# Unread matmuls in TensorE's pauses: the first batch, the last rows, the routing and the first expert tile of a ViT block

## The chip, the core and the metric

The program runs on one NeuronCore of one Trainium2 chip. The metric is the device time of one launch in microseconds. TensorE does the matmuls and runs at one of two granted clocks, 1.2 or 2.4 GHz; the profile gives the granted clock as a fraction (0.50 and 1.00). VectorE (DVE), ScalarE (ACT) and GpSimd (POOL) do the elementwise work, SyncE (SP) issues most DMAs. PSUM has eight banks of 128 x 512 float32; TensorE writes only there.

## The reference

The input is 8 images of 5 x 128 x 128. All is float32.

```
tokens = patchify(x, 8)                          # 8 x 256 rows of 320
h = layernorm(tokens @ W) * gamma                # rows of 256
h = concat(cls_tok, h)                           # 257 rows per image
h = h + attention(layernorm(h))                  # 16 heads of 16, rotary, softmax, w_out, b_out
xn = layernorm(layernorm(h)) * gamma + beta
probs = softmax(xn @ router_w.T / 1.5);  w, idx = top_k(probs, 2)
y = sum over the 2 experts of w * (silu(xn @ W1[e]) @ W2[e])     # 8 experts, 256 -> 1024 -> 256
h = h + (y + layernorm(h))
```

The kernel computes only the two chosen experts of each row, so it sorts the 2056 rows (twice each) into 40 tiles of 128 rows, each tile of one expert.

## The kernel before

Each engine has its own program (the blocks `sync`, `gpsimd`, `scalar`, `vector`, `tensor`), and semaphores tie them together. The order of the work on every engine is written out by hand.

**Start.** The images are turned by TensorE into columns (`x_turned0`, 12 groups of transposes), image by image projected (`project_u`), normed, turned (`turn_z`) and projected to q, k and v (`project(j, "q")`, `project(j, "k")`, `project_v(j)`). `turn_setup` transposes constants; `cls_scores(j)` makes the scores of the class token. On DVE `set_up` copies the constants from PSUM and counts `setup_dve` up to 6.

**Attention loop.** A loop over `k` from 0 to 80 follows; `k = 8 * i + s` is step `s` of image `i`. In step `k` TensorE first runs `scores`: 4 matmuls of one quarter of the heads into `s_ps`, whose maximum DVE then takes (`maximum`, L1010), and, 7 steps behind (`LAG`), 4 matmuls into `st_ps` that ACT exponentiates. `scores(k)` waits for `maximum(k - 1)`, since both use the one `s_ps`. Then, by step, TensorE runs `weigh` (the product with v), `turn_max`, `out_project(i)`, `turn_xn(i)`, `logits(i)`, and the projections of later images. In the first image (`k` below 7) there is no `st_ps` work and no `weigh`. For the last image the steps are placed by the lists in `plan`: `out_project(7)` at `k` = 73, `turn_xn(6)` at 73, `logits(6)` at 75, `turn_xn(7)` at 76, `logits(7)` at 77. Before `turn_xn` TensorE waits for ACT's `xn` (L803), before `logits` for ACT's copy of the transposed rows (L771).

**Routing.** DVE finds the two largest logits of each row (rows of images 0 to 4 earlier, the rest after `k` = 80), TensorE ranks them with triangular matmuls (`rank_group`), and DVE computes each row's place. 34 bfloat16 matmuls into bank 2 then sum one-hot matrices to the list of rows (`list_ready`), and 34 into bank 7 to the list of weights (`wlist_ready`). The first list gives POOL the rows to gather (`gid`). Meanwhile SP's queue brings the last ten 1 MB blocks of expert weights; DVE and TensorE wait for them before the first tile.

**Tiles.** A tile is `turn_g` (transpose the gathered rows), ACT's copy `xgt` (L918), `gemm1` (16 matmuls, two banks), Silu on ACT, and `gemm2` (8 matmuls). DVE copies the expert's W1 ahead (L1363). From tile 1 on, TensorE interleaves `gemm1(t)`, `turn_g(t + 1)` and `gemm2(t - 1)`.

All matmuls and the change's go through the helper `mm` (L1406). One float32 `mm` appears as two MATMUL and two LDWEIGHTS records, a bfloat16 one and a transpose as one of each.

Of the kernel before, what the change touches and what calls it, by code (L numbers as in the profile page):

```python
# [18 lines left out]
NP_ = GRID * GRID  # L19
# [111 lines left out]
def vit_block(nc, x, cls_tok, tok_w, tok_gamma, w_qkv, w_out, b_out, f_gamma, f_beta, router_w, w1, w2,  # L131
# [24 lines left out]
    with ctx:  # L156

        keep = Region(base[0])
        eye = keep.add("eye", [P, P])
        trib = keep.add("trib", [P, P], BF16)  # L160
        onesb = keep.add("onesb", [P, P], BF16)
        tab = keep.add("tab", [P, T_END])
# [142 lines left out]
        bank = [s_ps[:, 0:BANK], s_ps[:, BANK:], st_ps[:, 0:BANK], st_ps[:, BANK:],  # L305
                o_ps[0][:, :], o_ps[1][:, :], m_ps[0][:, :], m_ps[1][:, :]]
# [17 lines left out]
        setup_ready, setup_act, setup_dve = sem("setup_ready"), sem("setup_act"), sem("setup_dve")  # L324
# [66 lines left out]
        def due(what, k):  # L391
            return DUE.get((what, k))


        def has(j):
            return 0 <= j < B
# [1007 lines left out]
        def _(pe):  # L1404
            def mm(out_, lhs, rhs, start, stop):
                return pe.matmul(out_, lhs, rhs, start=start, stop=stop)  # L1406
# [110 lines left out]
            def turn_z(j):  # L1517
                m, full = use_bank("zt", j)
                pe.wait_ge(z_ready, 2 * j + 2)
                for t in range(2):  # L1520
                    for kk in range(KC):
                        c0 = kk * NP_ + t * P
                        last = pe.transpose(m[:, c0:c0 + P], z[:, t, kk * P:(kk + 1) * P], eye[:, :])  # L1523
                last.then_inc(full, 1)
# [29 lines left out]
            def out_project(i):  # L1554
                m, full = use_bank("op", i)
                pe.wait_ge(oc_ready, 2 * i + 2)
                for t in range(2):
                    for c in range(KC):
                        last = mm(m[:, t * D:(t + 1) * D], oc[:, i % 2, c, t * P:(t + 1) * P], wo_t[:, c, :], c == 0, c == KC - 1)
                last.then_inc(full, 1)  # L1560
# [17 lines left out]
            def cls_select():  # L1578
# [5 lines left out]
                        last = mm(m[:, c0:c0 + 4], om[:, half, c * P:(c + 1) * P], tab[:, T_SEL:T_SEL + 4], True, True)  # L1584
                last.then_inc(full, 1)

            def rank_group(n):
                t0, t1 = GROUPS[n]
                nt = t1 - t0
                ranks = bank[2 if n == 0 else 0][:, 0:E * nt]  # L1590
                pe.wait_ge(mask_ready, n + 1)
                mm(ranks, trib[:, :], mask[n][:, :, 1:nt + 1], True, False)
                pe.wait_ge(scan_ready, n + 1)
                last = mm(ranks, onesb[:, :], above[n][:, :, 0:nt], False, True)
                if n == 1:
                    last = mm(bank[1][:, 0:E], onesb[:, :], above[n][:, :, nt], True, True)
                last.then_inc(rank_ready, 1)
# [54 lines left out]
            turn_setup()  # L1652
            project_v(0)
            turn_z(1)
            pe.wait_ge(setup_dve, 2)
            pe.wait_ge(cls_set, CLS_SETS)
            cls_scores(0)
            for k in range(LAST):
                i, s = divmod(k, 8)
                n, nt = k, k - LAG  # L1660
                if k == 4:
                    pe.wait_ge(setup_dve, 6)
                    for kk in range(KC):
                        last = mm(bank[3][:, 0:E], oq[:, 0, kk * P:(kk + 1) * P], r_turn[:, kk, :], kk == 0, kk == KC - 1)
                    last.then_inc(setup_ready, 1)
                if k == LAG:
                    pe.wait_ge(setup_dve, 7)
                if k == 8 * B:
                    turn_max(B - 1, 1)
                scores(n if 0 <= n < 8 * B else None, nt if 0 <= nt < 8 * B else None)  # L1670
                for gr in range(4):
                    if due(f"weigh{gr}", k) is not None:
                        weigh(due(f"weigh{gr}", k), gr)
                if s == 0:
                    if has(i - 1) and k < 8 * B:
                        turn_max(i - 1, 1)
                    if has(i + 1):
                        project(i + 1, "q")
                if s == 1 and has(i + 2):
                    project_u(i + 2)  # L1680
                if k < 72 and due("xnt", k) is not None:
                    turn_xn(due("xnt", k))
                if s == 2 and has(i + 1):
                    project(i + 1, "k")
                if k == AT_SEL:
                    cls_select()
                if s == 4 and has(i):
                    turn_max(i, 0)
                if k == AT_RANK:
                    rank_group(0)  # L1690
                if due("op", k) is not None:
                    out_project(due("op", k))
                if k >= 72 and due("xnt", k) is not None:
                    turn_xn(due("xnt", k))
                if due("lg", k) is not None:
                    logits(due("lg", k))
                if k == AT_OP:
                    m, full = use_bank("c_op", 0)
                    taken(pe, "c_sel", 0)
                    for c in range(KC):  # L1700
                        last = mm(m[0:B, 0:D], occ[:, c, :], wo_t[:, c, :], c == 0, c == KC - 1)
                    last.then_inc(full, 1)
                if k == AT_BASE:
                    m, full = use_bank("c_xnt", 0)
                    pe.wait_ge(cu2_ready, 1)
                    for kk in range(KC):
                        last = pe.transpose(m[:, kk * B:(kk + 1) * B], xnc[:, kk * P:(kk + 1) * P], eye[0:B, 0:B])
                    last.then_inc(full, 1)
                if k == AT_CLG:
                    m, full = use_bank("c_lg", 0)  # L1710
                    taken(pe, "c_xnt", 0)
                    for kk in range(KC):
                        last = mm(m[0:B, 0:E], xntc[:, kk, :], r_t[:, kk, :], kk == 0, kk == KC - 1)
                    last.then_inc(full, 1)
                if s == 6 and has(i + 1):
                    project_v(i + 1)
                if s == 7:
                    if has(i + 1):
                        cls_scores(i + 1)
                    if has(i + 2):  # L1720
                        turn_z(i + 2)
                if k == AT_TURN:
                    m, full = use_bank("c_turn", 0)
                    pe.wait_ge(c_prob, 2)
                    for t in range(2):
                        pe.transpose(m[:, t * P:(t + 1) * P], pcq[:, t * P:(t + 1) * P], eye[:, :])
                    pe.transpose(m[0:1, 2 * P:3 * P], pcq[:, NP_:NTOK], eye[:, :]).then_inc(full, 1)
                if k == AT_PV:
                    cls_weigh()

            rank_group(1)

            oh_order = [17 * k + t for n in range(2) for k in range(2) for t in range(*GROUPS[n])]
            oh_start = {17 * k + GROUPS[n][0]: 2 * n + k + 1 for n in range(2) for k in range(2)}
# [2 lines left out]
            for c in iv_order:  # L1737
                if c in oh_start:
                    pe.wait_ge(oh_ready, oh_start[c])
                if c // 17 not in got:  # L1740
# [3 lines left out]
                last = mm(bank[2][:, 0:2 * SLOTS], ohp[:, c, :], vals[:, c, 0:2, :].rearrange("p v s -> p (v s)"),  # L1744
                          c == iv_order[0], c == iv_order[-1])
            last.then_inc(list_ready, 1)
            for c in range(34):
                if c % 17 == 0:
                    pe.wait_ge(wv_ready, c // 17 + 1)
                last = mm(bank[7][:, 0:3 * SLOTS], ohp[:, c, :], vals[:, c, 2:5, :].rearrange("p v s -> p (v s)"), c == 0, c == 33)  # L1750
            last.then_inc(wlist_ready, 1)

            def turn_g(t, par):
                wait(pe, xg_in[par], 8 * (t - par) + 16)
                wait(pe, xgt_ready, t)
                for k in range(KC):
                    last = pe.transpose(bank[4][:, k * P:(k + 1) * P], xg[:, par, k * P:(k + 1) * P], eye[:, :])  # L1757
                last.then_inc(x_turned, 1)

            def gemm1(t, par):  # L1760

                wait(pe, xgt_ready, t + 1)
                wait(pe, w1_ready, KC * (t + 1))
                for half in range(2):
                    wait(pe, silu_done, 2 * t - 3 + half)
                    for c in range(4):
                        for k in range(KC):
                            f0 = (half * 4 + c) * P
                            last = mm(bank[2 * par + half][:, c * P:(c + 1) * P], w1c[:, par, k, f0:f0 + P],
                                      xgt[:, par, k, :], k == 0, k == KC - 1)  # L1770
                    last.then_inc(g1_ready, 1)
# [14 lines left out]
            pe.wait_ge(w_mid_in, 16 * len(MID))  # L1786
            pe.wait_ge(w_late_in, 16 * (E + MID.start))
            turn_g(0, 0)
            gemm1(0, 0)
            turn_g(1, 1)  # L1790

# [30 lines left out]
```

## Time and profile before

| what | value |
|---|---|
| runs | 615.25, 617.95, 621.65 us; median 617.95 |
| profiled execution | 623.14 us, of which span 621.2 us |
| TensorE busy (matmul) | 561.6 us, 90% of the span |
| DVE, POOL, ACT busy | 301.2, 256.2, 231.1 us |
| mean granted TensorE clock | 0.946 |
| DMA | 37.81 MB, 400 GB/s in the slices around 300 us, near idle for most of the rest |

The span runs from the first to the last instruction; the profiled execution lasted 1.9 us longer. In the page's table of 40 slices each slice is 15.5 us; a busy digit of 9 is 90% or more. The chain of waits is the list of the work that ended last, followed back from the end: time that stands in it is time that the kernel's end waited for.

### The profile page before, as it was taken

How to read it: one execution, taken by the hardware profiler on the slowest of the kernel's cores; microseconds unless marked ns; L12 is line 12 of the kernel's file. 1: busy time of each engine (PE TensorE's matmuls, PEld its weight loads, DVE VectorE, ACT ScalarE, POOL GpSimd, SP SyncE). 2: the span in 40 equal slices, each digit the busy share in tenths (PEclk: the TensorE clock that was granted, in tenths of full speed). 3: DMA queues.
4: the chain of work that ended last, by engine and by line, in shares of the span. 5: the costliest groups of instructions: out<-in, count | busy, mean ns of one | idle time of the engine just before them, and what ended most of it. 6: DMA issues, size and time to landing. Idle time of an engine off the chain costs nothing.

```text
span 621.2 us, 12889 instructions
## 1 busy us (share of the span) xinstructions
PE 561.6 (90%) x4610; PEld 458.4 (74%) x4611; DVE 301.2 (48%) x639; ACT 231.1 (37%) x386; POOL 256.2 (41%) x349
## 2 busy tenths in 40 slices
PE   2888999999999998896269999999999999999993
PEld 2765666676766665464169999999999999999993
DVE  7576486877787877826861222222222222222210
ACT  2522354656665656624212222222222222222220
POOL 3365264456445530114022444444444444444421
PEclk9988799999999999967569999999999999999998
DMA  9600000000001023448921222222222222222221
GB/s 225 195 2 2 3 3 3 3 20 18 20 22 35 22 87 89 121 136 310 400 69 35 35 34 34 41 34 42 34 34 34 36 40 34 42 34 34 34 22 21
DMA packets 27090, 37.81 MB, mean 61 GB/s; under 512 B 2712, under 2 KB 22960, under 8 KB 27056
## 3 DMA queue, kind: packets, MB, share of 16 engines
q1 hardware_dynamic: 17136, 24.14, 11.8%
q0 software_dynamic: 7680, 10.49, 10.7%
q10 hardware_dynamic: 2240, 2.70, 1.5%
q8 instruction: 24, 0.39, 0.3%
q14 instruction: 10, 0.08, 0.0%
HBM read 27.48 MB, written 9.58 MB: 60 GB/s over the span
## 4 chain that ended last, share of the span: by engine, by line
PE 81%; DVE 11%; issue 3%; ACT 2%; ACTq 1%; POOLq 0%; SPq 0%; POOL 0%; DMA 0%; DVEq 0%
PE m_ps L1406 25%; PE s_ps L1406 22%; PE o_ps L1406 17%; PE st_ps L1406 13%; DVE mx L1010 3%; PE o_ps L1757 1%; ACTq L471 1%; PE m_ps L1605 1%; ACT xt L736 1%; DVE vals L1354 1%; DVE ot L1036 1%; PE m_ps L1523 1%; PE m_ps L1514 1%; DVE h L1050 1%; DVE oc L1043 1%
## 5 line engine op out<-in xcount | busy, mean ns | idle before, releaser
L1010 DVE TENSOR_REDUCE mx<-s_ps 128x4 f32<-128x1024 f32 x64 | 77.9, 1217 | 51.2 <-PE s_ps L1406 51.1
L698 POOL DMA_INDIRECT out<-yb,s_idx x34 | 65.8, 1935 | 85.8 <-DVE yb L1368 85.8
L791 ACT ACTIVATE pt<-st_ps 128x1024 f32<-128x1024 f32 x60 | 61.5, 1024 | 62.0 <-PE st_ps L1406 62.0
L1406 PE MATMUL s_ps<-kr,qm 32*128 32x256 f32 x512 | 76.4, 418 | 8.4 <-DVE mx L1010 8.3
L1406 PEld LDWEIGHTS s_ps<-xgt,w1c 128*128 128x128 f32 x640 | 76.4, 196 | 2.3 <-ACT xgt L918 1.4
L1406 PE MATMUL s_ps<-xgt,w1c 128*128 128x128 f32 x640 | 76.7, 279 | 1.0 <-ACT xgt L918 1.0
L1406 PEld LDWEIGHTS st_ps<-xgt,w1c 128*128 128x128 f32 x640 | 74.5, 192 | 2.4 <-ACT xgt L918 1.4
L1406 PE MATMUL st_ps<-xgt,w1c 128*128 128x128 f32 x640 | 74.8, 275 | 1.2 <-ACT xgt L918 1.2
L1406 PE MATMUL m_ps<-w_sb,ht 128*128 x320 | 72.4, 379 | 0.0
L1406 PE MATMUL o_ps<-w_sb,ht 128*128 x320 | 72.4, 379 | 0.0
L1406 PE MATMUL st_ps<-qm,km 32*128 32x256 f32 x480 | 69.6, 408 | 0.0
L1406 PEld LDWEIGHTS s_ps<-kr,qm 32*128 32x128 f32 x512 | 45.7, 192 | 31.3 <-DVE mx L1010 18.2
L1363 DVE COPY w1c<-w_sb 128x1024 f32 x80 | 52.1, 694 | 26.3 <-issue 22.8
L1406 PEld LDWEIGHTS o_ps<-w_sb,ht 128*128 128x128 f32 x320 | 59.3, 190 | 7.3
L1406 PEld LDWEIGHTS m_ps<-w_sb,ht 128*128 128x128 f32 x320 | 59.2, 190 | 7.2
L926 ACT ACTIVATE ht<-st_ps 128x512 f32<-128x512 f32 x40 | 23.9, 598 | 108.4 <-PE st_ps L1406 108.4
L926 ACT ACTIVATE ht<-s_ps 128x512 f32<-128x512 f32 x40 | 23.9, 597 | 106.9 <-PE s_ps L1406 106.9
L1368 DVE TENSOR_SCALAR yb<-m_ps,lwt 128x256 f32<-128x256 f32 x20 | 9.7, 483 | 101.3 <-PE m_ps L1406 101.3
L1368 DVE TENSOR_SCALAR yb<-o_ps,lwt 128x256 f32<-128x256 f32 x20 | 9.7, 484 | 94.8 <-PE o_ps L1406 94.8
L620 POOL TENSOR_TENSOR turned<-turned,sin 128x512 f32<-128x512 f32 x14 | 19.1, 1365 | 68.7 <-DVE qr L1001 40.9
L686 POOL DMA_INDIRECT xg<-xn_rows,g_idx x34 | 34.3, 1009 | 26.9 <-POOL g_idx L685 26.9
L1406 PEld LDWEIGHTS st_ps<-qm,km 32*128 32x128 f32 x480 | 42.0, 188 | 1.1 <-issue 0.8
(280 smaller groups left out, 812.0 us busy)
## 6 DMA issues: line engine op xcount, KB each, us to landing
w_sb<-w SPq DMA_DIRECT2D x16, 1024.0 KB, 8.7
out<-h SPq DMA_DIRECT2D x6, 256.0 KB, 2.6
xn_rows<-xn SPq DMA_DIRECT2D x6, 256.0 KB, 4.8
xin<-x SPq DMA_DIRECT2D x8, 128.0 KB, 4.5
xin<-x ACTq DMA_DIRECT2D x8, 128.0 KB, 5.4
wq_raw<-w_qkv SPq DMA_DIRECT2D x1, 768.0 KB, 7.4
xg<-xn_rows,g_idx POOLq DMA_INDIRECT x34, 2.8
out<-yb,s_idx POOLq DMA_INDIRECT x34, 4.1
```

The source lines that it names most:

```text
L471: eng.dma_start(xin[b:P:B, c0:c1, :, :, :].rearrange("p c r w q -> p c (r w q)"), x[b, c0:c1].rearrange("c (h r) w -> h c (r w)", r=PATCH) ...
L620: step.done(pool.tensor_tensor(out=turned[:, which, :, :], in0=turned[:, which, :, :], in1=sin[:, :].unsqueeze(1).to_broadcast([P, KC, NP_ ...
L686: pool.indirect_dma_start(xg[:, par, :], None, xn_rows[:, :], bass.IndirectOffsetOnAxis(rows, 0)).then_inc(xg_in[par], 16)
L698: pool.indirect_dma_start(out[:, :], bass.IndirectOffsetOnAxis(rows, 0), yb[:, par, :], None, compute_op=ALU.add).then_inc(y_added, 16)
L736: act.activation(dst, src, ACT.Copy).then_inc(xt_act, 1)
L791: act.activation(pt[:, n % 4, :, :, :].rearrange("p r t q -> p (r t q)"), st_of(n)[:, :], ACT.Exp, scale=1.0 / HD ** 0.5).then_inc(exp_don ...
L926: act.activation(ht[:, par, half * 4:half * 4 + 4, :], bank[2 * par + half].rearrange("p (c q) -> p c q", c=4), ACT.Silu).then_inc(silu_do ...
L1010: dve.tensor_reduce(out=mx[:, i % 2, :, col0:col0 + 2], in_=s_ps[:, :].rearrange("p (r t k) -> p t r k", r=2, t=2), op=ALU.max, axis=AX.X) ...
L1036: dve.transpose(ot[:, :], o_ps[gr % 2][:, 0:NP_]).then_inc(o_turned, 1)
L1363: dve.tensor_copy(w1c[:, par, k, :], w1_sb[:, e, k, :]).then_inc(w1_ready, 1)
L1368: dve.tensor_scalar(yb[:, par, :], bank[5 + par][:, 0:D], lwt[:, bass.ds(t, 1)], None, ALU.mult).then_inc(y_ready, 1)
L1406: return pe.matmul(out_, lhs, rhs, start=start, stop=stop)
```

## The change

A new function `keep_busy(b, n)` issues `n` float32 matmuls on TensorE, each with the 128 x 128 identity `eye` as the stationary and the first 256 columns of the constant table `tab` as the moving operand, into bank `b`. They wait for nothing and signal nothing; no one reads what they write. It is called at nine kinds of places: 3 matmuls before the first `cls_scores`; 1, 2 and 2 at `k` = 3, 4 and 5 (the wait for `setup_dve` 6, which stood at the head of `k` = 4, is also put ahead of the first of these); 2, 1, 1 and 1 at `k` = 73, 75, 76 and 77, between `out_project` and `turn_xn`; 7 before and 9 after `rank_group(1)`; 8 between the two lists of 34 matmuls; and 2 between `turn_g(0, 0)` and `gemm1(0, 0)`. These are 39 matmuls. Nothing is removed.

```diff
+            def keep_busy(b, n):
+                for _ in range(n):
+                    mm(bank[b][:, 0:NP_], eye[:, :], tab[:, 0:NP_], True, True)
...
             project_v(0)
             turn_z(1)
+            keep_busy(4, 3)
             pe.wait_ge(setup_dve, 2)
             pe.wait_ge(cls_set, CLS_SETS)
             cls_scores(0)
...
                     out_project(due("op", k))
+                if 73 <= k < 78:
+                    keep_busy(3, (2, 0, 1, 1, 1)[k - 73])
                 if k >= 72 and due("xnt", k) is not None:
                     turn_xn(due("xnt", k))
...
+                if k == 3:
+                    pe.wait_ge(setup_dve, 6)
+                if 3 <= k <= 5:
+                    keep_busy(2, (1, 2, 2)[k - 3])
                 if s == 6 and has(i + 1):
                     project_v(i + 1)
...
+            keep_busy(3, 7)
             rank_group(1)
+            keep_busy(3, 9)
...
             last.then_inc(list_ready, 1)
+            keep_busy(3, 8)
             for c in range(34):
...
             turn_g(0, 0)
+            keep_busy(3, 2)
             gemm1(0, 0)
```

## Rows read from the trace of the kernel before

**Rows 1.** Windows: length, busy us of each engine, granted clock, DMA share, GB/s.

```profile
42.88:46.08 3.20, 3.20 (x11) 2.18 (x8) 1.23 (x1) 0.00 (x0) 0.00 (x0) 0.50 0.02 5
56.70:70.02 13.32, 11.19 (x46) 6.84 (x46) 5.97 (x12) 1.99 (x4) 8.25 (x12) 0.50 0.00 1
264.80:274.60 9.80, 9.80 (x54) 5.28 (x50) 2.75 (x9) 2.12 (x3) 0.00 (x0) 0.50 0.55 186
288.70:322.60 33.90, 15.58 (x109) 13.53 (x110) 27.71 (x71) 7.68 (x15) 8.24 (x9) 0.50 0.78 292
...
340.00:400.00 60.00, 60.00 (x419) 56.65 (x418) 14.73 (x26) 15.15 (x32) 26.52 (x32) 1.00 0.22 35
```

**Rows 2.** Chain of waits: start us, us, what; the price of a matmul.

```profile
64.95 3.71 PE m_ps L1406 x8
...
329.83 3.46 PE o_ps L1406 x16
```

**Rows 3.** Timeline of TensorE, start: start, us, what, [idle before <-releaser].

```profile
41.72 0.41 PE L1406 MATMUL m_ps<-qr,kcb 128*32 128x256 f32 x2 [1.75 <-DVE wo_t L1075]
...
43.88 3.11 PE L1406 MATMUL m_ps<-zt,wqkv_t 128*128 128x256 f32 x8
...
51.84 1.99 PE L1406 MATMUL m_ps<-zt,wqkv_t 128*128 128x256 f32 x8
```

**Rows 4.** Timeline of the first image, steps k = 3 to 7.

```profile
53.76 1.13 PE L1406 MATMUL s_ps<-kr,qm 32*128 32x256 f32 x8
...
56.22 1.93 PE L1406 MATMUL s_ps<-kr,qm 32*128 32x256 f32 x8 [0.78 <-DVE mx L1010]
...
59.47 2.08 PE L1406 MATMUL s_ps<-kr,qm 32*128 32x256 f32 x8 [0.80 <-DVE mx L1010]
...
62.87 2.08 PE L1406 MATMUL s_ps<-kr,qm 32*128 32x256 f32 x8 [1.33 <-DVE mx L1010]
...
70.48 1.23 DVE L1010 TENSOR_REDUCE mx<-s_ps 128x4 f32<-128x1024 f32 x1 [4.26 <-PE s_ps L1406]
```

**Rows 5.** Timeline of TensorE, last rows: a turn and the two last logits.

```profile
286.70 0.84 PE L1605 MATMUL m_ps<-eye,xn 128*128 128x128 f32 x4 [1.44 <-ACT xn L803]
...
288.31 1.66 PE L1406 MATMUL m_ps<-r_t,xnt 128*128 128x8 f32 x8 [0.78 <-ACT xnt L771]
...
291.91 1.85 PE L1406 MATMUL m_ps<-r_t,xnt 128*128 128x8 f32 x8 [0.78 <-ACT xnt L771]
```

**Rows 6.** Timeline of the routing, DVE and TensorE.

```profile
290.10 2.88 DVE L1169 TENSOR_TENSOR ohp<-pop,tab 128x1280 bf16<-128x1280 int32 x2
...
297.29 0.23 PE L1406 MATMUL s_ps<-mask,trib 128*128 128x56 bf16 x1 [3.52 <-DVE mask L1142]
...
302.64 0.82 PE L1406 MATMUL st_ps<-vals,ohp 128*128 128x80 bf16 x10 [4.79 <-DVE vals L1325]
...
306.53 1.29 PE L1406 MATMUL st_ps<-vals,ohp 128*128 128x80 bf16 x17 [2.12 <-DVE vals L1325]
...
313.05 1.88 PE L1406 MATMUL m_ps<-vals,ohp 128*128 128x120 bf16 x17 [5.23 <-DVE vals L1354]
```

**Rows 7.** Chain of waits from the second list to tile 1.

```profile
315.38 1.88 PE m_ps L1406 x17
317.26 0.45 PE o_ps L1757 x2
...
318.65 5.74 PE s_ps L1406 x32
...
325.77 3.84 PE st_ps L1406 x32
```

**Rows 8.** Timeline of TensorE, the first transposes of the images.

```profile
12.35 1.94 PE L1433 MATMUL s_ps<-eye,xs 128*128 128x128 f32 x8 [1.07 <-DVE xs L982]
...
15.63 1.04 PE L1433 MATMUL s_ps<-eye,xs 128*128 128x128 f32 x8
```

**Rows 9.** Window in which the stream of weights ends, columns as in rows 1.

```profile
313.00:314.00 1.00, 0.95 (x10) 0.95 (x11) 1.00 (x2) 0.00 (x0) 0.00 (x0) 0.50 0.60 133
```

## The prediction

> **What bounds the kernel now.** I read the windows first. TensorE ran at 1.2 GHz (granted clock 0.50) in four stretches of 3.2, 13.3, 9.8 and 33.9 us, 60.2 us together, and at 2.4 GHz in the long run of tiles, where it is busy in all of 60 us [rows 1]. Whatever the start, the last image and the routing gain or lose is therefore carried to the end; nothing in the tiles catches up. So the question is which part of the 60.2 us has a slow TensorE on the chain of waits. The chain says that in the first two stretches TensorE and DVE's maximum take turns, and that in the third TensorE alone works. In the fourth it is busy 15.58 of 33.9 us and DVE 27.71 [rows 1]: there DVE is the chain until the second list, and then TensorE again, through the first tile's gemm1 [rows 7]. The change puts matmuls ahead of the first, inside the second and inside the fourth stretch; the third is left as it is.
>
> **Price of one unread matmul.** It has 256 moving float32 columns. Eight of that size took 3.46 us at the full clock, 0.43 us each; four took 3.71 us at the half clock, 0.93 us each [rows 2]. That is 39 x 0.43 = 17 us at best and 36 us at worst, nearly all meant for waits.
>
> **The start, 3 matmuls.** They cost 3 x 0.43 = 1.3 us and TensorE stood idle for 1.75 us there [rows 3], so they are hidden by DVE's work on the constants; were the clock low they would need 2.8 us and delay the class scores by 1.0. After this idle time the clock fell, and the projection to q of image 1 took 3.11 us, where the same number of matmuls took 1.99 later [rows 3]: 1.1 us. The first scores took some 0.5 us more than the 1.13 of a later step [rows 4, 3]. Gain 1.6 us if the clock stays.
>
> **First image, 1 + 2 + 2.** Scores and maxima alternate. At the full clock a step's scores take 1.13 us, at the half clock 1.93, 2.08 and 2.08 in steps 4, 5 and 6 [rows 4]: 0.80 + 0.95 + 0.95. project_v(1) took 3.71 us for eight records [rows 2], and a projection of that size 1.99 [rows 3]: 1.7. The scores of step 7 ran from 68.66 (the end of project_v) to 70.48, 1.8 us, where I take 1.2: 0.6. Sum 5.0 us. Against it: with faster scores DVE's other work of steps 4 and 5 (the class row's maximum, the statistics), now partly beside slow scores, comes between two maxima. I set 0.4 us for it, so 4.6. The matmuls themselves: one (0.43) before step 4, where TensorE waited 0.78; two (0.86) in step 4, where the wait was 0.80, with 0.8 us more idle split around the turn of the maxima; two in step 5, with 1.33 idle [rows 4]. Hidden at the full clock. At the half clock each pair needs 1.9 us and delays the next scores by about 1.0 and 0.5 us. The early wait for `setup_dve` 6 costs nothing: DVE counts it before its first maximum, and TensorE waited for that maximum at k = 1. Queued behind the new matmuls is the next step's scores, and behind them the maximum.
>
> **Last rows, 2 + 1 + 1 + 1.** The first two stand before a wait of 1.44 us for ACT [rows 5], hidden. The one before logits(6) fits in 0.78 us [rows 5]. The one before turn_xn(7) has no wait of its own at the half clock: up to 0.9 us lost. At the full clock logits(6) is shorter (1.66 us for work that is weight loads) and makes room. Gain if the clock stays: about half of 1.66 and of 1.85 and 0.4 of the turn, but then DVE, which runs a 2.88 us operation from 290.10 [rows 6], would be next: it would reach the last logits about 1.3 us earlier, no more. Bounds -1.3 and +1.3. Between single short matmuls TensorE still idles most of the time here, so I take 0.
>
> **Routing, 7 + 9 + 8.** Seven need 3.0 us in a wait of 3.52 before the ranks; nine 3.9 in one of 4.79; eight 3.5 in one of 5.23 [rows 6]. Hidden at the full clock. At the half clock they need 6.5, 8.4 and 7.4 us. Seven cold would delay the ranks, and DVE's whole chain behind them, by 3.0. But dense work brought the clock back elsewhere (at 46.1, 70.0, 274.6 and 322.6) [rows 1], so I expect part of them at each clock and take -0.5. Between the nine and the eight lie only the list products, 0.82 and 1.29 us with 2.12 idle before the second [rows 6]; I expect the clock to fall once more there, and the eight to bring it back before the second list ends: nothing is due in their 5.23 us. The first list's end (1.29 us) may come 0.3 earlier or not.
>
> **Second list and first tile.** The last 17 products took 1.88 us, the turn 0.45, and gemm1 of tile 0 5.74 us against 3.84 of tile 1 at the full clock [rows 7]. Gains: the products between 0 and 0.9, since no row shows such products at the full clock and half is the most; I take 0.7. Turn 0.2. gemm1 1.9. The two matmuls before it take 0.9 us and ACT's copy `xgt` leaves 0.94 (from 317.71 to 318.65) [rows 7]: hidden, with nothing to spare; at the half clock 0.9 lost. Sum 2.8.
>
> **Sum.** 1.6 + 4.6 + 0 - 0.5 + 2.8 = 8.5 us off the profiled execution's 623.14, which gives 614.6. The median of the runs shown, 617.95, is 5.2 below that execution, and the runs spread over 6.4 us. Where the clock falls probably differs from run to run, and a run that lost less has less to give back. So I take 7.5 us off the median: **610.5 us**.
>
> **Does this kind of matmul hold the clock?** The trace has stationary identities before a rise: eight transposes of the images went from 1.94 to 1.04 us with only more transposes between [rows 8]. So transposing work was followed by the full clock. The Trainium skill, "TensorE: Matmul & The Clock Gate", Part 4 (PE-mode transpose), says that the full clock does not engage for transposes, as they don't count as busy in the same way. Here the trace disagrees, and the new matmuls are ordinary ones with an identity. By that rule, stretched to them, the change would give rival A's 624 us.
>
> **Rivals.**
> A. The clock does not react, and the matmuls run at half clock. Price, by the terms above: 1.0 at the start, 1.0 + 0.5 in the first image, 0.9 at turn_xn(7), 3.0 at the ranks, some 0.6 more at the lists, 0.9 before gemm1: 7.9 us, to 626; with the first stretches partly warm some 6, so **624**. The point that decides is the seven before the ranks, since DVE waits directly behind. For it: most of the second stretch was 84% busy (11.19 of 13.32) and stayed slow [rows 1]. Against it: rows 8, and the rises after dense work. Chance 0.08.
> B. The clock is held only at places, for instance at the start but falls in the first image all the same, or before gemm1. Then the pairs delay scores by up to 1.5 us, bring the clock back some us sooner, and 2 to 5 us are left: **614.5**. For it: single short matmuls leave gaps of 0.3 to 1 us. Chance 0.27.
> C. The stream of weights sets the first tile. It ends between 313 and 314 (DMA share 0.60 in that window) [rows 9], the second list's products began at 315.38 [rows 7]. The chain may come about 1.5 us earlier before it meets the stream. As the stream starts when image 7's weighing is done, it moves with the start's gain; only gains of the last rows and the routing are capped. This keeps the sum from growing by more than 1.3 and is inside the forecast.
> D. More is won: the third stretch also shortens. There TensorE is busy in all of 9.8 us at half clock [rows 1], worth up to 4.9 us; no matmul was put there, and only an earlier rise by chance could shorten it: **606**. Chance 0.07. The Trainium skill, the same page, "HAM oscillation", prices slow time at one minus the clock's share. By that, half of the first, second and fourth stretch, 25 us, would come back and the time would be 593. The rows speak against it, DVE being the chain in most of the fourth; I give 0.01 to anything below 600.
>
> **Chances.** Forecast 0.57, B 0.27, A 0.08, D 0.08 with its tail. A measurement of this kernel can tell about 1% (6.2 us) from no change. Faster by over 1% is below 611.8: about 0.42 of the forecast's 0.57, 0.03 of B and all of D: 0.53. Slower by over 1%, above 624.1, 0.05 of A. Same 0.42. The range takes in B and the forecast's bounds: **605 to 618**.
>
> **What would show it.** In the changed profile: granted clock 1.00 from the start through the first image, project(1, "q") at 2.0 us, scores of steps 4 to 6 at 1.1 and project_v(1) at 1.9. The wait before the ranks shrinks to under 0.6 us, and DVE's wait for them must not grow. gemm1 of tile 0 takes 3.8 us. The tiles stay as they are. I am wrong if the steps of the first image stay at 2.08 us, if DVE waits over 1 us for the ranks, or if the gain of the start is not found again as an earlier end of the last image.

## The result and the profile after

The changed kernel takes 612.10 us (median of 16 runs, 610.48 to 615.65). The kernel before took 621.72 us beside it (16 runs, 615.25 to 623.45). The ratio is 0.987, 95% interval 0.9843 to 0.9896: 1.0 to 1.6% faster. Every ratio here is taken from fast runs alone (an execution over 1.5% above the fastest of its kernel is left out) beside those of the kernel before, so it can differ a little from the quotient of the two medians, which is 0.985 here. The profiled executions are 623.14 and 612.13 us, spans 621.2 and 610.3. So the profile of before is one of its longer runs, and a gain from profile to profile (11.0 us) is larger than the usual one (9.6 between the medians).

The windows of the kernel after, with the columns of [rows 1]: the first image, the three stretches that follow around the last image and the routing, and a piece of the tiles.

```profile
42.90:65.40 22.50, 21.60 (x136) 14.81 (x136) 14.75 (x26) 6.79 (x13) 11.86 (x15) 1.00 0.01 2
260.40:267.20 6.80, 6.80 (x40) 3.09 (x42) 3.20 (x11) 1.02 (x1) 0.00 (x0) 0.51 0.52 177
267.40:297.80 30.40, 23.56 (x179) 16.84 (x176) 21.92 (x59) 11.19 (x20) 9.64 (x24) 1.00 0.77 302
297.90:301.30 3.40, 3.40 (x19) 2.86 (x17) 2.81 (x14) 1.00 (x2) 0.00 (x0) 0.52 1.06 383
340.00:400.00 60.00, 60.00 (x413) 56.52 (x413) 14.24 (x24) 16.42 (x35) 27.09 (x35) 1.00 0.24 37
```

The first two slow stretches of [rows 1] are gone, of 33.9 us in the fourth 3.4 are left, and the third, where nothing was put, is 6.8 instead of 9.8 us. The tiles are as they were. Now the timeline of TensorE in the first image (start, us, what, idle before), against [rows 3, 4].

```profile
42.21 0.41 PE L1406 MATMUL m_ps<-qr,kcb 128*32 128x256 f32 x2 [0.46 <-DVE wo_t L1075]
...
43.84 1.99 PE L1406 MATMUL m_ps<-zt,wqkv_t 128*128 128x256 f32 x8
...
55.06 1.13 PE L1406 MATMUL s_ps<-kr,qm 32*128 32x256 f32 x8 [0.35 <-DVE mx L1010]
...
56.34 1.03 PE L1406 MATMUL st_ps<-tab,eye 128*128 128x256 f32 x4
57.52 1.13 PE L1406 MATMUL s_ps<-kr,qm 32*128 32x256 f32 x8
58.58 1.13 PE L1406 MATMUL st_ps<-tab,eye 128*128 128x256 f32 x4
59.98 1.13 PE L1406 MATMUL s_ps<-kr,qm 32*128 32x256 f32 x8 [0.27 <-DVE mx L1010]
61.04 1.99 PE L1406 MATMUL m_ps<-wqkv_t,zt 128*128 128x256 f32 x8
```

The idle 1.75 us before the class scores are now 0.46, since the three matmuls fill the rest. The scores of steps 4, 5 and 6 take 1.13 us each, and the waits beside them have become the rows `st_ps<-tab,eye`, the unread matmuls. The same view of the last rows, the routing and the first tile, against [rows 5 to 7]:

```profile
283.76 1.03 PE L1406 MATMUL m_ps<-r_t,xnt 128*128 128x8 f32 x8 [0.34 <-ACT xnt L771]
284.64 3.27 PE L1406 MATMUL st_ps<-tab,eye 128*128 128x256 f32 x14
288.31 0.20 PE L1406 MATMUL s_ps<-mask,trib 128*128 128x56 bf16 x1 [0.40 <-DVE mask L1142]
...
297.54 1.14 PE L1406 MATMUL st_ps<-vals,ohp 128*128 128x80 bf16 x17 [2.34 <-DVE vals L1325]
298.47 5.03 PE L1406 MATMUL st_ps<-tab,eye 128*128 128x256 f32 x16
303.74 1.07 PE L1406 MATMUL m_ps<-vals,ohp 128*128 128x120 bf16 x17 [0.24 <-DVE vals L1354]
306.07 1.07 PE L1406 MATMUL m_ps<-vals,ohp 128*128 128x120 bf16 x17 [1.27 <-DVE vals L1354]
307.09 0.41 PE L1772 MATMUL o_ps<-eye,xg 128*128 128x128 f32 x2
307.34 1.03 PE L1406 MATMUL st_ps<-tab,eye 128*128 128x256 f32 x4
309.55 3.81 PE L1406 MATMUL s_ps<-xgt,w1c 128*128 128x128 f32 x32 [1.18 <-DVE w1c L1363]
```

gemm1 of tile 0 takes 3.81 us instead of 5.74. But it no longer waits for ACT's copy `xgt`; its wait names DVE's copy of W1, and the chain of waits says what that waited for (start, us, what):

```profile
283.56 23.03 DMA w_sb<-w
306.58 0.03 issue
...
309.55 3.82 PE s_ps L1406 x32
```

The stream of expert weights, whose end did not reach TensorE before, is now the last releaser of gemm1. Its last block landed at 306.58 us; the `...` stands for 1.5 us, mostly of instructions of DVE's sequencer (waits, register loads), and for the first copies of W1. The first copy, before and after, in DVE's timeline:

```profile
316.10 2.50 DVE L1363 COPY w1c<-w_sb 128x1024 f32 x4 [0.78 <-issue]
308.10 2.50 DVE L1363 COPY w1c<-w_sb 128x1024 f32 x4 [2.08 <-issue]
```

DVE already stood idle for the weights before, for 0.78 us; after, for 2.08.

**The ledger.** The starts of nine pieces of work cut each trace into parts. The kernels of the lower rows are those of the experiments below. S is the first class scores, 8 the first matmul into `st_ps` in step 8, X the turn of image 5's rows at step 66, R1 and R2 the two rank groups, L1 and L2 the second halves of the two lists, G0 and G1 gemm1 of tiles 0 and 1. All values are differences of starts in the timelines, one profile each, in us. The last column is from R1 to DVE's first copy of W1.

| kernel | S-8 | 8-X | X-R1 | R1-R2 | R2-L1 | L1-L2 | L2-G0 | G0-G1 | R1-W1 |
|---|---|---|---|---|---|---|---|---|---|
| before | 30.06 | 191.28 | 18.39 | 15.84 | 9.24 | 8.85 | 3.27 | 7.12 | 34.65 |
| after | 23.23 | 191.29 | 16.82 | 14.76 | 9.23 | 8.53 | 3.48 | 5.19 | 34.55 |
| after, second profile | 23.23 | 191.31 | 16.77 | 14.77 | 9.23 | 8.69 | 3.30 | 5.20 | 34.54 |
| start only | 23.23 | 191.29 | 15.18 | 15.70 | 9.25 | 8.69 | 3.27 | 6.63 | 34.74 |
| late only | 25.83 | 191.28 | 15.19 | 14.76 | 9.23 | 8.69 | 3.37 | 5.20 | 34.60 |
| 4 columns | 28.40 | 191.27 | 15.19 | 15.83 | 9.24 | 8.69 | 3.27 | 8.12 | 34.57 |
| transposes | 23.23 | 191.28 | 16.82 | 14.76 | 9.23 | 8.50 | 3.52 | 5.19 | 34.56 |
| first three only | 26.77 | 191.28 | 16.82 | 15.85 | 9.24 | 8.85 | 3.27 | 7.15 | 34.66 |
| 14 before the ranks | 23.23 | 191.30 | 16.80 | 17.24 | 8.92 | 8.39 | 2.25 | 5.22 | 34.65 |
| no 7 and 9 | 23.23 | 191.31 | 16.81 | 14.76 | 9.25 | 8.69 | 4.00 | 5.19 | 35.08 |
| step 66 | 23.23 | 191.32 | 13.51 | 14.75 | 9.24 | 8.69 | 3.32 | 5.20 | 34.55 |
| split | 23.23 | 191.29 | 16.81 | 14.77 | 9.24 | 8.69 | 2.30 | 5.23 | 32.56 |
| step 66 + split | 23.23 | 191.34 | 13.50 | 14.78 | 9.23 | 8.69 | 2.25 | 5.23 | 32.56 |
| the same, lean | 23.23 | 191.34 | 15.19 | 14.76 | 9.25 | 8.69 | 2.25 | 5.22 | 32.56 |

Two readings. From step 8 to X, through most of the attention, every kernel takes 191.3 us within 0.07: what the first image gains is carried there whole. And R1-W1 is 34.54 to 34.74 us in every kernel with the weights waited for together, but for 35.08 in one, whatever R1-R2 is (14.8 to 17.2). The DMA records say why: the last block lands 33.0 to 33.2 us after R1 in all of them (33.56 in the one), and the first copy starts 1.5 us after that.

### The profile page after: what moved, and what is told of

Same layout as the page of the kernel before. It is cut to its first block, busy times and chain, and to the rows that moved or that the text cites. A ratio compares the mean times of both kernels' runs of the same rounds, so it can differ in the third digit from the quotient of the medians.

```text
span 610.3 us, 13045 instructions
## 1 busy us (share of the span) xinstructions
PE 566.5 (93%) x4688; PEld 463.2 (76%) x4689; DVE 301.0 (49%) x639; ACT 230.8 (38%) x386; POOL 255.0 (42%) x349
## 4 chain that ended last, share of the span: by engine, by line
PE 78%; DVE 8%; DMA 5%; issue 3%; SPq 2%; ACTq 1%; ACT 1%; POOLq 0%; DVEq 0%; POOL 0%
PE m_ps L1406 24%; PE s_ps L1406 21%; PE o_ps L1406 17%; PE st_ps L1406 13%; DMA w_sb<-w 4%; DVE mx L1010 3%; PE o_ps L1772 1%; SPq L558 1%; DMA xin<-x 1%; ACTq L471 1%; ACT xt L736 1%; PE m_ps L1523 1%; PE m_ps L1514 1%; DVE ot L1036 1%; DVE h L1050 1%
## 5 line engine op out<-in xcount | busy, mean ns | idle before, releaser
L1406 PE MATMUL s_ps<-kr,qm 32*128 32x256 f32 x512 | 72.5, 400 | 6.2 <-DVE mx L1010 6.0
L1406 PEld LDWEIGHTS s_ps<-xgt,w1c 128*128 128x128 f32 x640 | 74.5, 192 | 2.5 <-issue 1.5
L1406 PE MATMUL s_ps<-xgt,w1c 128*128 128x128 f32 x640 | 74.8, 275 | 1.2 <-DVE w1c L1363 1.2
L1406 PE MATMUL st_ps<-qm,km 32*128 32x256 f32 x480 | 68.2, 401 | 0.0
L1406 PEld LDWEIGHTS s_ps<-kr,qm 32*128 32x128 f32 x512 | 43.7, 184 | 27.9 <-DVE mx L1010 15.7
```

## The experiments

### One half of the change at a time

Only the start: the calls at `k` = 73 to 77, around the ranks, between the lists and before gemm1 are taken out.

```diff
-                if 73 <= k < 78:
-                    keep_busy(3, (2, 0, 1, 1, 1)[k - 73])
...
-            keep_busy(3, 7)
             rank_group(1)
-            keep_busy(3, 9)
...
-            keep_busy(3, 8)
...
-            keep_busy(3, 2)
             gemm1(0, 0)
```

> Only the 3 matmuls before the first class scores and the 1, 2 and 2 of steps 3 to 5 are there; the ones of the last rows, the ranks, the lists and the first tile are left out. Theory (the clock stays at full speed through the first image and the gain is carried to the end): step 8's scores begin 6.8 us earlier after the first class scores than in the kernel before, as with the whole change, and the run is 6 to 7 us below the kernel before (about 615). The slow stretch of the last rows and the routing is there as before: gemm1 of tile 0 takes 5.7 us. Rival (the early gain is lost to the stream of weights or to DVE in the last image): under 4 us below, above 618.

Measured: ratio to the kernel before 0.992 (0.9888 to 0.9953), 614.14 us against 618.65. S-8 is 23.23 us, 6.83 below before. gemm1 of tile 0 is slow again:

```profile
308.92 5.25 PE L1406 MATMUL s_ps<-xgt,w1c 128*128 128x128 f32 x32 [0.96 <-ACT xgt L918]
```

The theory holds in the trace; the gain over the kernel before is 4.5 us between the medians and about 5 by the ratio, rather than 6 to 7. S-8 without matmuls in the first image is not always 30.06, as the next two experiments show (25.83 and 28.40), so the 6.83 belongs to this pair of profiles, and other runs have less to give back.

Only the late part: the calls before the class scores and at `k` = 3 to 5 are taken out; the moved wait for `setup_dve` stays.

```diff
-            keep_busy(4, 3)
...
-                if 3 <= k <= 5:
-                    keep_busy(2, (1, 2, 2)[k - 3])
```

> Only the matmuls of the last rows, the ranks, the lists and the first tile are there; the ones of the start and of the first image are left out. Theory (each part acts where it stands): from the first ranks to tile 1's gemm1 the time is 2.5 to 3 us shorter than before, and the run is 2 to 4 us below the kernel before (618 to 620); the scores of steps 4 to 6 stay at 1.9 to 2.1 us. Rival (the late part alone gives nothing, since the stream of weights ends when it ends): within 1 us of the kernel before.

Measured: 0.9946 (0.9911 to 0.9981), 616.47 us, 2.2 below the kernel before. R1 to G1 is 41.25 us against 44.32 before and 41.19 with the whole change: 3.1 us. Of steps 4 to 6 only step 6 is slow in this profile; my expectation that they stay at 1.9 to 2.1 us was wrong for two of three. Timeline, steps 4 to 6:

```profile
54.77 1.13 PE L1406 MATMUL s_ps<-kr,qm 32*128 32x256 f32 x8 [0.79 <-DVE mx L1010]
57.23 1.13 PE L1406 MATMUL s_ps<-kr,qm 32*128 32x256 f32 x8 [1.01 <-DVE mx L1010]
59.69 2.08 PE L1406 MATMUL s_ps<-kr,qm 32*128 32x256 f32 x8 [1.33 <-DVE mx L1010]
```

Nearly the same waits, the same work, and the clock fell about two steps later than in [rows 4]. The first slow stretch of [rows 1] is absent too: from the scores of step 0 to those of step 1 it is 2.99 us here, as in the changed kernel, against 4.63 before. So without the matmuls of the start the time varies more: even without its longest run, of 623.20, this kernel spreads over 7.5 us (612.72 to 620.19, 9 runs), and the changed kernel over 5.2 (16 runs). The two halves' ratios multiply to 0.9866, against 0.987 for the whole: they add up.

### Is it the clock? Four columns instead of 256

```diff
-                    mm(bank[b][:, 0:NP_], eye[:, :], tab[:, 0:NP_], True, True)
+                    mm(bank[b][:, 0:4], eye[:, :], tab[:, 0:4], True, True)
```

> All 39 unread matmuls are there, each with 4 moving columns instead of 256. Theory (the gain comes only from the clock, which needs TensorE to be really at work): the four slow stretches come back, steps 4 to 6 take 1.9 to 2.1 us, and the run is within 1.5 us of the kernel before. Rival (the gain comes from something else in the change, such as the earlier wait or instructions that keep the queue going): steps 4 to 6 at 1.1 us and a run near 612.

Measured: 1.0014 (0.9971 to 1.0057), 620.86 us: no change. The windows of its four slow stretches, columns as in [rows 1]:

```profile
43.80:47.00 3.20, 3.20 (x8) 2.35 (x8) 1.16 (x1) 0.00 (x0) 0.00 (x0) 0.52 0.02 5
57.50:67.50 10.00, 9.46 (x35) 6.69 (x34) 5.38 (x11) 1.40 (x3) 8.08 (x12) 0.51 0.00 1
265.80:269.00 3.20, 3.20 (x30) 1.43 (x27) 0.81 (x3) 1.02 (x1) 0.00 (x0) 0.54 0.92 312
286.30:320.00 33.70, 26.65 (x165) 25.56 (x165) 26.06 (x70) 6.61 (x12) 4.87 (x6) 0.50 0.71 265
```

All four are back. So neither the moved wait nor the instructions themselves bring anything. In the last row TensorE's matmul column is busy for 26.65 us, more than the 15.58 us of [rows 1], and the column of weight loads, which overlap the matmuls, for 25.56; yet it ran at half clock throughout.

### Four transposes instead of each matmul

```diff
-                    mm(bank[b][:, 0:NP_], eye[:, :], tab[:, 0:NP_], True, True)
+                    for q in range(4):
+                        pe.transpose(bank[b][:, q * P:(q + 1) * P], tab[:, 0:P], eye[:, :])
```

> Each unread matmul of 256 columns is replaced by four unread transposes of 128 columns, which take about the same time at the full clock (four turns of z took 0.44 us from first start to the next work). Theory (transposes hold the clock as other matmuls do): steps 4 to 6 at 1.1 us, slow stretches as with the change, a run near 612 to 614. Rival (transposes don't count as work for the clock, the rule of the Trainium skill's page TensorE: Matmul & The Clock Gate, Part 4): the clock falls in the first image, the transposes take twice their time and delay the scores and the ranks, a run of 621 to 626.

Measured: 0.9891 (0.9838 to 0.9944), 612.33 us, and in the ledger the changed kernel's line to within 0.04 us. Timeline and window of the first image:

```profile
56.08 1.04 PE L1591 MATMUL st_ps<-eye,tab 128*128 128x128 f32 x8
57.26 1.13 PE L1406 MATMUL s_ps<-kr,qm 32*128 32x256 f32 x8
58.32 1.09 PE L1591 MATMUL st_ps<-eye,tab 128*128 128x128 f32 x8
```

```profile
42.90:65.10 22.20, 21.28 (x146) 14.99 (x142) 14.72 (x25) 6.51 (x12) 11.85 (x15) 1.00 0.01 2
```

Eight transposes take the time of two matmuls of 256 columns (1.04 us and 1.03), and the clock stayed at 1.00 over the 22.2 us. They stand among ordinary matmuls, but there four-column matmuls did not hold it. The Trainium skill, "TensorE: Matmul & The Clock Gate", Part 4 (PE-mode transpose), says that the full clock does not engage for transposes, as they don't count as busy in the same way. This run disagrees for float32 transposes.

### Are the five in the first image needed?

The start's three alone: "start only" without the calls at `k` = 3 to 5.

```diff
-                if 3 <= k <= 5:
-                    keep_busy(2, (1, 2, 2)[k - 3])
```

> Of the 39 unread matmuls only the 3 before the first class scores. Theory (each group holds the clock only behind itself): project(1, q) at 2.0 us, but the scores of steps 4 to 6 partly at 1.9 to 2.1; from the first class scores to step 8's 26 to 28.4 us, where 23.2 is the time without a fall and 28.4 to 30.1 was the kernel before. Rival (the first three are enough for the first image): 23.2 us.

A single run, 618.88 us. S-8 is 26.77, in the range that I gave (26 to 28.4). Windows, and the scores of steps 4 and 5 in the timeline:

```profile
40.00:55.50 15.50, 14.26 (x87) 10.14 (x88) 10.36 (x23) 4.88 (x9) 6.36 (x6) 1.00 0.01 2
55.70:65.90 10.20, 8.07 (x30) 4.68 (x27) 5.91 (x12) 1.40 (x3) 8.30 (x12) 0.50 0.00 1
```

```profile
55.16 1.67 PE L1406 MATMUL s_ps<-kr,qm 32*128 32x256 f32 x8 [0.78 <-DVE mx L1010]
...
58.15 2.07 PE L1406 MATMUL s_ps<-kr,qm 32*128 32x256 f32 x8 [0.80 <-DVE mx L1010]
```

A group holds the clock only around itself: the three save the first stretch, the five the second, 3.5 us in this pair. All profiles together bear that out, more strongly for the five. With the five there, or transposes in their place (ten profiles), the clock never fell in the second stretch; without them (before, late only, 4 columns, first three only) it always did. With the three there (eleven profiles) it never fell in the first stretch; without them it fell in the kernel before and in "4 columns", but not in "late only".

### Too many: 14 instead of 7 before the ranks

```diff
-            keep_busy(3, 7)
+            keep_busy(3, 14)
             rank_group(1)
```

> The change with 14 unread matmuls before the second rank group instead of 7. At the full clock they take 6.0 us where the wait for the mask leaves 3.7. Theory (too many matmuls hold up DVE's chain, but the copies of W1 wait for the stream of weights, which leaves DVE 1.3 us): from the first ranks to the second 17.1 us instead of 14.8; from the first ranks to DVE's first copy of W1 35.7 us instead of 34.6; the run about 1 us slower than the changed kernel, near 613. Rival (no cover by the stream): 2.4 us slower than the changed kernel, 614.5.

Measured: 613.37 us, ratio 0.9913 (0.9874 to 0.9952). R1-R2 grows by 2.5 us, since 6.3 us of matmuls are longer than the wait:

```profile
284.55 6.29 PE L1406 MATMUL st_ps<-tab,eye 128*128 128x256 f32 x28
290.68 0.19 PE L1406 MATMUL s_ps<-mask,trib 128*128 128x56 bf16 x1
```

Yet DVE's copy of W1 starts 34.65 us after R1 as always, where I had expected 35.7; DVE's idle time before it is 0.16 us instead of 2.08. G1 comes 0.8 us later than in the changed kernel, counted from R1 (42.02 against 41.19). The stream covered 1.65 of 2.5 us, where I had said 1.3.

### Without the 7 and the 9

```diff
-            keep_busy(3, 7)
             rank_group(1)
-            keep_busy(3, 9)
```

> The change without the 7 and the 9 unread matmuls around the second rank group; those of the last rows, the 8 between the lists and the 2 before gemm1 stay. Theory (on DVE's stretch the clock of the ranks doesn't matter, and the 8 bring it back in time for the first tile): from the first ranks to the second 14.8 us, from there to the second half of the first list 9.2, gemm1 of tile 0 to that of tile 1 5.2 us, a run within 0.5 us of the changed kernel. Rival (the 16 are needed, since the 8 alone run at the half clock into the second list): the second list's first products start over 1 us later and gemm1 of tile 0 is partly slow, 6 us or more from gemm1 to gemm1.

A single run, 612.86 us. R1-R2, R2-L1 and G0-G1 are those of the changed kernel, though the ranks and the first list run at half clock; the 8 bring the clock back during themselves:

```profile
297.63 1.29 PE L1406 MATMUL st_ps<-vals,ohp 128*128 128x80 bf16 x17 [2.12 <-DVE vals L1325]
298.72 4.74 PE L1406 MATMUL st_ps<-tab,eye 128*128 128x256 f32 x16
303.99 1.07 PE L1406 MATMUL m_ps<-vals,ohp 128*128 128x120 bf16 x17 [0.54 <-DVE vals L1354]
```

L2-G0 is 0.5 us longer, behind a W1 copy that is 0.5 later: the last block of weights landed at 307.19, 33.56 us after R1 instead of 33.03. One run can't say whether that belongs to the edit; in "lean" below, which leaves out the same 16, it is 33.06. So no run shows a gain from the 16 matmuls.

### Step 66: the third stretch

In the changed kernel TensorE has a wait for DVE's `om` in step 66, ahead of the third stretch:

```profile
256.73 0.66 PE L1610 MATMUL m_ps<-eye,xn 128*128 128x128 f32 x4 [1.72 <-DVE om L1288]
```

Four matmuls are put into it. The added `wait_ge` makes sure that DVE has read bank 5 before they write there.

```diff
+                if k == 66:
+                    pe.wait_ge(o_turned, 4 * (B - 1))
+                    keep_busy(5, 4)
                 if k < 72 and due("xnt", k) is not None:
                     turn_xn(due("xnt", k))
```

> The change and 4 more unread matmuls at step 66, in the wait of 1.7 us for DVE's om. Theory (the clock falls in the third stretch because of this wait, and the matmuls hold it): from the first turn of xn after the wait to the first ranks 13.5 to 14 us instead of 16.8 (15.2 where the slow stretch is a third of the 10 us of before), the run 609 to 611. Rival (the work behind the wait is too thin, logits of 8 columns and scores of 32 rows, so the clock falls there all the same): 15.2 to 16.8 us and a run near 612.

Measured: 608.82 us (608.29 to 611.96), ratio 0.9873 (0.9822 to 0.9924). That ratio alone does not set it apart from the changed kernel (0.987); the parts of the trace do. X-R1 is 13.51 us. Timeline at the wait for `om`, and windows from there on:

```profile
254.67 1.99 PE L1406 MATMUL o_ps<-tab,eye 128*128 128x256 f32 x8
256.50 0.62 PE L1610 MATMUL m_ps<-eye,xn 128*128 128x128 f32 x4
```

```profile
254.80:270.00 15.20, 15.20 (x144) 10.30 (x144) 7.59 (x24) 6.40 (x10) 2.32 (x8) 1.00 0.54 174
270.00:292.00 22.00, 17.16 (x106) 12.88 (x102) 17.78 (x50) 6.80 (x14) 7.32 (x16) 1.00 0.96 373
```

The clock did not fall in that stretch, and the work there is all TensorE's, so the gain is whole: 3.3 us against the changed kernel's profile, 4.9 against the kernel before's 18.39. The fall in the routing is there and longer, 6.8 us from 293.0 on instead of 3.4, but DVE is the chain there, and R2-L1 and L1-L2 are not longer for it.

### Split: is the stream of weights the new bound?

The last two of the ten blocks, which the first tile's gemm1 does not read, get a semaphore of their own.

```diff
...
-                        sp.dma_start(w2_sb[:, e, :, :], w2_v[:, e, :, :]).then_inc(w_late_in, 16)
+                        sp.dma_start(w2_sb[:, e, :, :], w2_v[:, e, :, :]).then_inc(w_last_in, 16)
...
-            dve.wait_ge(w_late_in, 16 * (E + MID.start))
+            dve.wait_ge(w_late_in, 16 * E)
...
-            pe.wait_ge(w_late_in, 16 * (E + MID.start))
+            pe.wait_ge(w_late_in, 16 * E)
             turn_g(0, 0)
             keep_busy(3, 2)
             gemm1(0, 0)
             turn_g(1, 1)
+            pe.wait_ge(w_last_in, 16 * MID.start)
```

> The change, with a semaphore of its own for the last 2 of the 10 blocks of weights (W2 blocks): DVE's copies of W1 and the first tile's turn wait for the 8 blocks of W1 alone, and only TensorE waits for the last two, after the first tile's gemm1. Theory (the stream of weights ends last before tile 0 in the changed kernel): DVE's first copy of W1 comes 1.3 us earlier after the first ranks (33.3 instead of 34.6), gemm1 of tile 0 begins 0.9 us earlier, bounded by ACT's xgt, and the run is about 611. Rival (the stream is not the bound, DVE's own chain is): no difference, 612.

Measured: 610.91 us (4 runs, 610.79 to 612.20), ratio 0.9899 (0.9835 to 0.9963); the time does not separate it from the changed kernel, the trace does. R1-W1 falls from 34.55 to 32.56 us (I had expected 33.3), with no idle time of DVE before the copy, G0 comes 1.0 us earlier after R1 (35.00 against 36.00; expected 0.9), and the chain of waits has ACT's copy where the DMA stood:

```profile
305.99 1.07 PE m_ps L1406 x17
307.06 0.29 PE o_ps L1772 x2
...
307.43 0.82 ACT xgt L918 x2
308.25 0.04 issue
308.29 1.72 PE s_ps L1406 x13
```

So the stream delayed gemm1 by 1.0 us, and behind it stands the chain of DVE's products, the turn and `xgt`.

### Both, and lean

"Both" is the two edits above together.

> The 4 matmuls at step 66 and the separate semaphore together. Theory (the two add up, since an earlier last image starts the stream earlier too): the sum of both gains, 2 to 4 us below the changed kernel, 608 to 610. Rival (one hides the other): no more than the better of the two.

Measured: 609.27 us (607.33 to 609.68), ratio 0.9862 (0.9814 to 0.9909). In the ledger it has X-R1 13.50 and L2-G0 2.25, the sum of both. The profiled execution is 607.67 us, 4.5 below the changed kernel's; the medians of 6 runs do not separate it from step 66 alone (608.82), so that the two gains add up is shown in the parts and not in the time.

"Lean" is both without the 7 and the 9. Beside it the changed kernel ran again (its second profile is in the ledger).

> Step 66's matmuls and the separate semaphore, without the 7 and 9 around the ranks. Theory (nothing waits for the 16): 607.3 to 609.7 us, as with them. Rival (the clock comes back later): 1 to 2 us more.

> The changed kernel once more, beside the lean one on the same chip: 610.5 to 613.5 us, 2.5 to 3.5 us above the lean one.

Measured: lean 609.23 us (607.61 to 610.95), ratio 0.9838 (0.979 to 0.9886); the changed kernel again 612.13 us (611.77 to 615.98), ratio 0.9883 (0.9848 to 0.9918). Both as expected, 2.9 us apart, and their ranges do not overlap: lean is faster than the changed kernel. "Both" (607.33 to 609.68) lies below the changed kernel's range too, but did not run beside it. In lean's profile X-R1 is 15.19 and not 13.5: the four matmuls at step 66 don't hold the clock in every execution.

## Why the prediction was right, point by point

**Start, 1.6 us.** Right in this pair of profiles. From the scores of step 0 to those of step 1 it was 46.92 - 42.29 = 4.63 us before and 45.77 - 42.78 = 2.99 after: 1.64. The matmuls were hidden, as foreseen: 0.46 us of the wait is left. But "late only" shows 2.99 us with nothing put there, so a run in which this stretch does not fall has none of the 1.6 to give back.

**First image, 4.6 us.** Right, slightly low. S-8 gained 6.83, less 1.64 leaves 5.2. The clock's part was priced at 5.0, and scores, projection and step 7 came out near it; the 0.4 that I had set off for DVE's other work between the maxima did not show.

**Third stretch, 0.** The sum left it alone, and this profile gave 1.6 us there (18.39 to 16.82). No matmul stands there, so I count it as luck: 15.2, 16.8 and 18.4 are found in kernels with nothing put there, though the changed kernel's second profile has 16.8 again. Where the clock held it is 13.5. Rival D had this, at 4.9 us; step 66 shows the 4.9 (18.39 to 13.51).

**Last rows, 0, bounds -1.3 and +1.3.** The size was off: R1-R2 fell by 1.1 us, near the bound. The clock held in the last rows (1.00 from 267.4 to 297.8). DVE's 2.88 us operation did not quite become the limit: DVE still waited 0.36 us for the last logits, 0.81 before. Nearly all of this gain was lost again behind it, see rival C.

**Routing, -0.5.** It was 0: R2-L1 is 9.24 and 9.23. The fall around the second half of the first list, which starts at 297.54, and the return during the eight came as forecast (half clock from 297.9 to 301.3), and nothing was due there. Leaving out 16 of the 24 changed no part but L2-G0, by 0.5 us in a single run and not in "lean".

**Second list and first tile, 2.8.** gemm1 gave 1.93 (1.9 foreseen). The products (1.88 to 1.07 us) and the turn gave 1.0 (L2-G0 is 3.27 before and 2.30 in "split"), but then TensorE stood idle for 1.18 us, for W1, so that L2-G0 is 3.48. From R1 to G0 the gain is 1.2 us, 1.1 of it because gemm1 used to start 2.55 us after the first copy of W1 and now starts 1.45 after.

**Rival C.** Here the prediction was too kind. I let the chain come 1.5 us earlier before it met the stream. DVE's copy of W1 had met it already: DVE idled 0.78 us before it in the kernel before, and R1-W1 is 34.65 before and 34.55 after. Only TensorE had room behind it, 1.1 us (2.55 less 1.45). The row that I read, 0.60 DMA share between 313 and 314 [rows 9], showed the traffic going down, and not when DVE's wait could end: the last block landed at 314.58, and the copy started 1.5 us after that. I also wrote that only gains of the last rows and the routing are capped; those of the products and the turn are too, and they were in my sum. The last rows, L1-L2, the products and the turn gained 2.2 us, and 1.2 arrived at gemm1. The split gives the other 1.0 back.

**The clock's answer.** Rival A fell: the matmuls held the clock, and the one group that ran partly at half clock, the eight between the lists, took 5.03 us and still ended before its wait did. What a clock that stays low under full-width matmuls would cost is not shown, since that was not met. Rival B did not occur in either profile of the changed kernel; "first three only" shows a clock held at the start that falls in the first image all the same.

**The sum.** Late parts 3.1 us (2.3 foreseen), start and first image 6.8 (6.2), third stretch 1.6 (0), less 0.5 because the program's first work began later: 11.0 of profile to profile, 8.5 foreseen. The ratio says 1.3%, 1.2% foreseen. The time itself came out near by some luck. The base was too low: the median of the three runs shown was 617.95, that of 16 runs 621.72, 3.8 more. The gain was too low as well, 7.5 us against 9.6 between the medians. The two errors nearly cancel, and 1.6 us are left between 610.5 and 612.1. That runs differ by where the clock falls is borne out: the kernel before took 614.05 us at a mean granted clock of 0.965 and 623.16 at 0.946 in one set, and "4 columns" 615.03 at 0.962 and 623.07 at 0.947.

## What to carry to other kernels

Where TensorE is the bound behind a wait, the wait costs twice: itself and the slow clock after it. Unread matmuls of full width put into the wait, as many as the wait holds at the full clock, take back the second part, and here they made the time steadier too (a spread of 5.2 us against 8.2, 16 runs each). Count a slow stretch only where TensorE ends the chain: 9.8 us in the third stretch were worth 4.9, 33.9 in the fourth 3.1. Look next for what is hidden just behind (here a DMA stream under one semaphore), since the first microsecond gained may run into it.

## What the runs showed of the hardware

Where the clock falls is not fixed by the program: the kernel before and "late only" have the same start, but for one moved wait, and gave S-8 of 30.06 and 25.83 us, and kernels with the same work in the third stretch gave X-R1 of 15.2, 16.8 and 18.4. With the four matmuls at step 66 it was 13.5 in two profiles and 15.2 in a third. In "4 columns" TensorE was busy for 26.65 of 33.7 us and stayed at half clock; in the changed kernel it was busy for 23.56 of 30.4 us and stayed at full. Which property of the matmuls makes the difference was not taken apart. Float32 transposes in their place held the clock as the matmuls did (1.00 over 22.2 us).
